# Scores first in each pair, row maxima sent first, three PSUM copies moved to ScalarE

**Trace summary.** How to read it: one execution, slowest core, us unless ns; L and a number is a source line. 1 busy time by engine, 2 the same in 40 slices (tenths; PEclk the granted TensorE clock), 3 DMA queues, 4 the chain that set the end, 5 groups by cost and what they waited for, 6 DMA issues and landing times.

```text
span 1274.0 us, 41173 instructions
## 1 busy us (share of the span) xinstructions
PE 1039.8 (82%) x17952; PEld 501.6 (39%) x17952; DVE 906.8 (71%) x1760; ACT 798.8 (63%) x882; POOL 450.1 (35%) x411
## 2 busy tenths in 40 slices
PE   2588878888887888878888788888878888788896
PEld 1234334343443434335343353434434343343434
DVE  8767686776777667686666867767777686867772
ACT  1358566674756657566575666757576585666764
POOL 4353251514415143250532506234162433515121
PEclk9699999999999999989989999998999899999999
DMA  1853647345274452645426464462745435373440
GB/s 53 163 105 70 125 83 149 72 96 100 61 151 87 95 94 63 139 87 108 96 56 131 87 120 85 86 121 67 150 87 106 94 73 126 79 139 68 92 86 11
DMA packets 114172, 122.96 MB, mean 97 GB/s; under 512 B 19053, under 2 KB 80877, under 8 KB 113886
## 3 DMA queue, kind: packets, MB, share of 16 engines
q1 hardware_dynamic: 113994, 120.33, 46.9%
HBM read 10.24 MB, written 4.19 MB: 11 GB/s over the span
## 4 chain that ended last, share of the span: by engine, by line
DVE 41%; PE 32%; SPq 10%; POOL 6%; issue 5%; ACT 4%; DMA 2%; DVEq 0%; ACTq 0%; POOLq 0%
DVE mx L681 17%; DVE gated L704 8%; SPq L315 5%; ACT arena L534 4%; SPq L323 3%; PE c_bank L927 3%; PE u_bank L956 3%; PE u_bank L844 3%; PE ring L940 3%; PE s_bank L883 3%; PE ring L905 3%; PE u_bank L850 2%; DVE v_dg L671 2%; DMA q_st<-m_parts 2%; DVE xn L606 2%
## 5 line engine op out<-in xcount | busy, mean ns | idle before, releaser
L549 ACT ACTIVATE arena<-ring 128x1024 f32<-128x1024 f32 x512 | 498.1, 1021 | 368.1 <-PE ring L905 368.0
L455 POOL TENSOR_TENSOR gated<-gated 128x512 f32<-128x512 f32 x128 | 174.2, 1361 | 592.5 <-DVE gated L704 591.3
L905 PE MATMUL ring<-t_st,w_st 99*32 99x512 bf16 x4096 | 279.4, 388 | 0.0
L534 ACT ACTIVATE arena<-ring 128x1024 f32<-128x1024 f32 (+1 forms) x256 | 218.0, 927 | 59.8 <-PE ring L940 59.6
L681 DVE TENSOR_REDUCE mx<-s_bank 128x1 f32<-128x512 f32 (+1 forms) x256 | 159.1, 622 | 100.3 <-PE s_bank L883 97.0
L905 PEld LDWEIGHTS ring<-t_st,w_st 99*32 99x32 bf16 x4096 | 113.2, 98 | 197.7 <-issue 117.4
L681 DVE TENSOR_REDUCE mx<-c_bank 128x2 f32<-128x384 f32 (+1 forms) x384 | 165.6, 459 | 0.0
L940 PE MATMUL ring<-q_st,k_st 64*64 64x64 bf16 (+2 forms) x4096 | 98.3, 218 | 68.5 <-DMA q_st<-m_parts 35.4
L917 PE MATMUL g_bank<-arena,weights 128*32 128x512 f32 x1024 | 144.3, 637 | 0.0
L917 PE MATMUL u_bank<-arena,weights 128*32 128x512 f32 x1024 | 138.1, 612 | 0.0
L940 PEld LDWEIGHTS ring<-q_st,k_st 64*64 64x64 bf16 x4096 | 68.0, 108 | 138.7 <-ACT arena L534 80.3
(11 more groups left out here) (115 smaller groups left out, 1336.8 us busy)
## 6 DMA issues: line engine op xcount, KB each, us to landing
gated<-gates SPq DMA_DIRECT2D x256, 256.0 KB, 5.4
t_st<-t_parts SPq DMA_DIRECT2D x96, 128.0 KB, 4.7
q_st<-q_parts SPq DMA_DIRECT2D x96, 128.0 KB
k_st<-k_parts SPq DMA_DIRECT2D x96, 128.0 KB, 2.5
xt<-in_x SPq DMA_DIRECT2D x16, 256.0 KB, 4.8
y<-in_x SPq DMA_DIRECT2D x16, 256.0 KB, 3.0
out<-y SPq DMA_DIRECT2D x16, 256.0 KB, 5.6
q_st<-m_parts SPq DMA_DIRECT2D x192, 4.0 KB, 2.3
```

What stands on the lines that cost most here:

```text
L455: nc.gpsimd.tensor_tensor(gated[:, 2 * j, :], gated[:, 2 * j, :], gated[:, 2 * j + 1, :], ALU.add).then_inc(halves_added, 1)
L534: nc.scalar.activation(prob_half[g // 4][:, g % 4, at:at + UNIT_WIDTH[n]], src, ACT.Exp).then_inc(prob_ready, 1)
L549: nc.scalar.activation(hid[:, gi % G_RING, :, :], ring[:, gi % 2, :, :], ACT.Gelu).then_inc(hid_ready, 1)
L905: ins = mm(ring[32 * q:32 * (q + 1), gi % 2, a, :], w1_st[:, t * P + 32 * q:t * P + 32 * (q + 1)], t_st[p][:, h, :], start=True, stop=True)
```

**Old kernel.**

| | before |
|---|---|
| median of 3 runs | 1273.54 us (1269.55 to 1276.46) |
| profiled execution, its own time | 1276.1 us |
| span of the trace | 1274.0 us |
| TensorE matmul (PE) busy | 1039.8 us (82%) |
| VectorE (DVE) busy | 906.8 us (71%) |
| ScalarE (ACT) busy | 798.8 us (63%) |
| GpSimd (POOL) busy | 450.1 us (35%) |
| mean granted TensorE clock | 0.952 |
| chain that ended last | DVE 41%, PE 32%, SyncE's queue 10%, POOL 6%, issue 5%, ACT 4%, DMA 2% |

**Task.**

```python
xn = layernorm(x)
# attention: 16 heads of 8, blocks of 64 tokens
q, k, v = xn @ Wq + bq, xn @ Wk + bk, xn @ Wv + bv      # split into heads
out0 = softmax(q[block 0] @ k.T * scale) @ v            # first block sees all keys
outw = softmax(q[block i] @ k[blocks i-1, i, i+1].T * scale) @ v
attn = concat(out0, outw) @ Wo + bo
# experts: 8 heads of 16, 16 experts of 64 hidden units, top 2
t = (xn @ Wm + bm) split into heads
w = softmax(t @ expert_emb); topw, topi = top_k(w, 2)
eo = gelu(t @ W1 + b1) @ W2 + b2                        # for every expert
ffn = (sum of topw * eo[topi]) @ Wo + bo
return x + attn + ffn
```

**Modification.** In each pair TensorE runs the score chunks ahead of the work beside, and VectorE takes the maxima ahead of its share of that work. SyncE issues the six transfers of the second half of the maxima ahead of the restacking of k and the load of y (it was behind both). The copies of t, of the second attention half (o_sb, group 1) and of the transposed output (oT) go from VectorE to ScalarE, each behind a named GELU group.

```diff
--- before.py
+++ after.py
@@ -109,9 +109,9 @@
         beside.update({TURN_XN: "xn", PROJ_T: "t", PROJ_Q: "q", PROJ_K: "k", LOGITS: "logits"})
     order = ["att1"] if with_out else []
     for i in range(PAIRS):
+        order += [("ch", 2 * i), ("ch", 2 * i + 1)]
         if i in beside:
             order.append(beside[i])
-        order += [("ch", 2 * i), ("ch", 2 * i + 1)]
         if i >= LAG:
             order.append(("sec", i - LAG))
     return order
@@ -341,9 +341,12 @@
                 sp.dma_start(y[:, :, :], x_rows[b]).then_inc(xr_in, 16)
                 y_s.up(16)
 
-            def softmax_phase(p, more):
+            def softmax_phase(b, p, more):
                 uses.phase(uses_of_softmax(more))
                 place_max(1, p)
+                if more:
+                    restack_k(1 - p)
+                load_y(b)
                 if more:
                     spread_gates()
 
@@ -362,8 +365,6 @@
                 place_max(0, p)
                 if early:
                     restack_q(1 - p)
-                    restack_k(1 - p)
-                load_y(b)
                 ring_s.up(GROUPS + 2 * NG)
 
             def prologue():
@@ -394,7 +395,7 @@
                 gelu_phase(0, 0, False, True, True)
 
             def body(b, p, more, more2, more3):
-                softmax_phase(p, more)
+                softmax_phase(b, p, more)
                 if more:
                     gelu_phase(b + 1, 1 - p, True, more2, more3)
                 else:
@@ -514,6 +515,18 @@
                 act.wait_ge(u_free, logits_free)
                 nc.scalar.activation(pz[:, :], z[:, :], ACT.Exp).then_inc(pz_ready, 1)
 
+            def take_t():
+                act.wait_ge(u_full, uses.full("t"))
+                nc.scalar.activation(t32[:, :], u_bank[:, :], ACT.Identity, bias=bias3[:, 2:3]).then_inc(u_free, 1)
+
+            def take_o1():
+                act.wait_ge(g_full, uses.full("att1"))
+                nc.scalar.activation(o_sb[:, 1, :], g_bank[:, :], ACT.Identity).then_inc(g_free, 1)
+
+            def take_oT():
+                act.wait_ge(g_full, uses.full("back"))
+                nc.scalar.activation(oT[:, :], g_bank[:, :], ACT.Identity).then_inc(g_free, 1)
+
             def take_q():
                 act.wait_ge(g_full, uses.full("q"))
                 nc.scalar.activation(q32[:, :], g_bank[:, :], ACT.Identity, bias=bq_scaled[:, :],
@@ -548,8 +561,14 @@
                         act.wait_ge((u_full, g_full)[n % 2], uses.full(("sec", n)))
                     nc.scalar.activation(hid[:, gi % G_RING, :, :], ring[:, gi % 2, :, :],
                                          ACT.Gelu).then_inc(hid_ready, 1)
+                    if with_out and gi == 2 * max(ATTEND_AT) + 1:
+                        take_o1()
+                    if with_out and gi == 2 * TURN_BACK:
+                        take_oT()
                     if early and gi == 2 * TURN_XN:
                         take_xnT()
+                    if early and gi == 2 * PROJ_T:
+                        take_t()
                     if early and gi == 2 * PROJ_Q:
                         take_q()
                     if early and gi == 2 * PROJ_K:
@@ -570,6 +590,10 @@
                 softmax_phase(more)
                 if more:
                     gelu_phase(True, more2)
+                else:
+                    uses.phase(USES_LAST)
+                    take_o1()
+                    take_oT()
 
             over_batches(prologue, body)
 
@@ -605,10 +629,6 @@
                 for j in range(NT):
                     nc.vector.tensor_scalar(xn[:, j, :], xt[:, j, :], mean_var[:, j, 0:1], rstd[:, j:j + 1],
                                             ALU.subtract, ALU.mult).then_inc(xn_ready, 1)
-
-            def take_t():
-                dve.wait_ge(u_full, uses.full("t"))
-                nc.vector.tensor_scalar(t32[:, :], u_bank[:, :], bias3[:, 2:3], None, ALU.add).then_inc(u_free, 1)
 
             R = NT * FH
 
@@ -704,10 +724,9 @@
                 nc.vector.scalar_tensor_tensor(gated[:, n, :], banks[at][:, :], b2col[:, n % 2:n % 2 + 1],
                                                gated[:, n, :], ALU.add, ALU.mult).then_inc(free[at], 1)
 
-            def take_o(grp):
-                at = place(f"att{grp}")
-                dve.wait_ge(full[at], uses.full(f"att{grp}"))
-                nc.vector.tensor_copy(o_sb[:, grp, :], banks[at][:, :]).then_inc(free[at], 1)
+            def take_o0():
+                dve.wait_ge(u_full, uses.full("att0"))
+                nc.vector.tensor_copy(o_sb[:, 0, :], u_bank[:, :]).then_inc(u_free, 1)
 
             def normalise_o(grp):
 
@@ -719,10 +738,6 @@
                 nc.vector.tensor_tensor(o_tok[:, :, HALF * grp:HALF * (grp + 1)].rearrange("p j (k d) -> p j k d", d=AD),
                                         heads[:, :, :, 0:AD], recip.unsqueeze(3).broadcast_to([P, NT, 8, AD]),
                                         ALU.mult).then_inc(free[at], 1)
-
-            def take_oT():
-                dve.wait_ge(g_full, uses.full("back"))
-                nc.vector.tensor_copy(oT[:, :], g_bank[:, :]).then_inc(g_free, 1)
 
             def finish():
                 dve.wait_ge(residual_ready, res_s.up())
@@ -746,32 +761,26 @@
                 if more:
                     route_gates()
                     take_gates()
-                take_o(0)
+                take_o0()
 
             def gelu_phase(with_out, early):
                 gates_s.up(32)
                 uses.phase(uses_of_gelu(with_out, early))
                 for i in range(PAIRS):
+                    take_max(2 * i)
+                    take_max(2 * i + 1)
                     if with_out and i == TURN_O0:
                         normalise_o(0)
                     if with_out and i == TURN_O1:
                         normalise_o(1)
                     if i == VALUES:
                         take_v()
-                    if with_out and i == TURN_BACK:
-                        take_oT()
                     if with_out and i == OUT:
                         finish()
-                    if early and i == PROJ_T:
-                        take_t()
                     if i == MAX0:
                         take_mT(0)
                     if early and i == LOGITS:
                         take_logits()
-                    take_max(2 * i)
-                    take_max(2 * i + 1)
-                    if with_out and i == max(ATTEND_AT):
-                        take_o(1)
                     if early and i == STATS:
                         norm_stats()
                     if early and i == NORM:
@@ -1050,13 +1056,13 @@
                     elif with_out:
                         pe.wait_ge(prob_ready, prob_s.at(-1))
                     hidden(2 * i, p)
-                    beside(i, with_out, early)
                     if with_out and i == 0:
                         attend(1, ATTEND_AT[i])
                     if i == 0:
                         pe.wait_ge(q_in, q_in_s.up(16 * (NTERM + 2)))
                         pe.wait_ge(k_in, k_in_s.up(16 * NTERM))
                     score_chunks(i, p)
+                    beside(i, with_out, early)
                     if with_out and i > 0 and i in ATTEND_AT:
                         attend(1, ATTEND_AT[i])
                     if i >= LAG:
```

**After the run.**

| | before | after |
|---|---|---|
| median | 1275.0 us (1269.55 to 1277.25, 4 runs) | 1183.71 us (1170.11 to 1184.16, 4 runs) |
| span of the trace | 1274.0 us | 1182.4 us |
| PE busy | 1039.8 us (82%) | 1030.7 us (87%) |
| DVE busy | 906.8 us | 877.1 us |
| ACT busy | 798.8 us | 821.9 us |

What follows compares the result with a forecast made beforehand. TensorE was taken as busiest in the GELU phase (46.83 of 55 us), idling largely for banks VectorE frees. 1.7 + 2.6 = 4.3 us per batch, times 15, is 65; 1273.5 less 65 is 1209 us, range 1175 to 1248 (8 in 10).

Steps and rivals of the forecast that it cites:

- The direction: Whole kernel: faster by over 0.5% at 0.88, within 0.5% at 0.07, slower at 0.05.
- The maxima's transfers: Start of the softmax phase: issuing the maxima's transfers ahead of k and y saves TensorE 1.7 us per batch.
- a small wait for the transfers: Start of the softmax phase: transfers end near 647.2, TensorE had come to them at 647.0, so a small wait stays.
- The order in a pair: GELU phase: scores ahead fill TensorE's bank waits and VectorE reduces while work beside runs; 2.6 us back per batch.
- Of the 8.2 us of idle time I expect 2.6 back per batch: GELU phase: of TensorE's idle time, 55 less 46.83 us, 2.6 us per batch returns.
- two large waits: GELU phase: TensorE idles 40.3 us ahead of the logits and 25.3 ahead of the turn back, 4.4 us per batch.
- The copies: GELU phase: three copies leave VectorE, which gates the banks, for ScalarE, 22.8 us free; no separate size given.
- my strongest rival: GELU phase: ScalarE's copies queue behind GELU groups, gated products free banks later; gains lost, 1288 us; slower had 0.05.
- gated products coming later: GELU phase, part of the rival: gated products, behind the work beside on VectorE, free their banks later; no separate size.

**Why the prediction held, and which term was mis-sized.**

The main cause of the measured outcome, 1275.0 to 1183.71 us, is the new order in a pair: scores ahead of the work beside on TensorE together with the maxima first on VectorE. That order alone took the kernel from 1279.52 to 1191.28 us (ratio 0.9322), and the GELU phase from 56.27 to 50.35 us at full clock.

- **The direction, and where.** The prediction was for 1209 us, in a range of 1175 to 1248, with the gain in the GELU phases' waits for a bank and in the wait for the transferred maxima. Both waits shrank or went, and 1183.71 us lies in the range, 25 us below the middle. That it does is partly luck: with the copies put back on VectorE the changed kernel took 1171.24 us, just under the range, so a term of the wrong sign made up for part of one that was too small.
- **The maxima's transfers: right in kind, near in size partly by luck.** I had put 1.7 us per batch, 25 us in all, on sending them first. That order alone took 1250.77 us against 1279.52, 29 us less; added to the order in a pair it took the kernel from 1191.28 to 1171.24, 20 us. TensorE's 35.4 us of waiting for these transfers went, and the exponentials of ScalarE took over as the limit (27.5 to 46.6 us of waiting for them). The prediction allowed for a small wait for the transfers and not for this one. In waits of TensorE the order thus gave 16 us, 1.1 per batch; some 13 us more, by an estimate, came from TensorE's clock, which was full in 14 of 15 softmax phases in that run against 6 before (a phase takes 17.52 us at full clock, and 19.18 with a slower stretch), and on which the prediction had put nothing.
- **The order in a pair: the term that was mis-sized.** The step was "Of the 8.2 us of idle time I expect 2.6 back per batch", from the scores filling the waits and VectorE's maxima running beside the other work. It measured 5.9 us per batch at full clock (56.27 to 50.35) with this order alone. I had named both mechanisms, but the only prices beside them were two large waits, for the logits and for the turn back, and the 2.6 was worked out from neither. With the new order these two fell from 65.6 to 32.4 us in all, 2.2 us per batch. The other 3.7 us came from the rest of the phase, such as the pair in which t is projected. The timelines show that the maxima left a chain that ran through each pair with work beside: projection 1.13, copy 0.67, maxima 1.26, gated product 0.89 us, each up to the start of the next, and then the next projection (the times are those of the pair of t). That pair went from 3.95 to 3.21 us, which is TensorE's own work without a gap. The bound to reckon with was that work: 47.3 us in a phase of 56.3.
- **The copies: wrong in sign.** I had counted it in favour that three copies leave VectorE, "which gates the banks", for an engine with room. Alone they gave 1.0031 (0.9969 to 1.0092), and with them put back on VectorE the changed kernel had 0.9152 against 0.9264 (the intervals just overlap) and 50.36 us against 50.95 for a GELU phase at full clock. In the old order the copy of t did stand on the path, and moving the copies alone shortened that pair from 3.95 to 3.64 us. But ScalarE came later to the copy of the second attention half, and TensorE's wait for it rose from 6.9 to 19.1 us over the run, which used the gain up. In the new order the pair of t takes 3.21 us with either engine's copy, and only the cost is left: TensorE's wait for the attention half was 12.9 us, and 1.6 us with VectorE's copy. That was the milder half of my strongest rival, ScalarE's copies in line behind GELU groups; its other half, gated products coming later, did not happen, since the maxima stand beside the projection and not in front of the gated product.
- **The two halves need each other.** With TensorE's order alone the kernel took 1276.45 us against 1279.94, and with VectorE's alone 1295.51. The prediction said this of neither. With one alone, VectorE idles 1.42 or 1.62 us in the pair of t, waiting for the projection or for the scores behind it; with both, 0.36 us.

The Trainium skill, "Perfetto Trace Analysis", section "Matmuls", says that independent groups of matmuls should rotate through PSUM banks so that one group's evacuation overlaps the next group's matmuls. The traces agree and add a condition: the banks rotated here before the change too, and the overlap came only when VectorE's list had the maxima in the place where TensorE's had the projection. The Trainium skill, "TensorEngine Tiling (Array Packing)", section "PSUM Bottleneck", advises using both ScalarE and VectorE for PSUM evacuation. Here both engines evacuated before the change already, and moving three more evacuations to ScalarE gained nothing (1.0031): what the pair of t won, TensorE lost in waiting for the copy of the attention half.

**What to carry to other kernels.**

When two engines hand banks to each other in fixed lists, write down the loop from one handover to the next and ask which pieces of it need not be there; the floor is the busiest engine's own work, and a wait's length in the profile says little about how much a shorter loop gives back. Change the order on both sides together: here each side alone gave -3.5 and +15.6 us, and both -88. Work moved off an engine with a large share of the chain gains nothing if the piece moved is not what the next engine waits for; it can even cost, because it then stands in the other engine's list. Ask of each piece by itself: here the copy of t won 0.3 us per batch, the copy of the attention half lost 0.8, and only the sum shows in the time.

**What the runs showed of the hardware.**

TensorE's clock fell for a few microseconds in many phases, in one kernel in some batches and not in others. Here are two softmax phases of the kernel after at the same piece of work. A line is start us, us, engine, line, operation [idle before]; a line with a colon is a window: its length, the busy time of TensorE, its weight loads, VectorE, ScalarE and GpSimd, TensorE's granted clock, the DMA share and GB/s.

```profile
605.12 0.42 PE L946 MATMUL ring<-q_st,k_st 64*64 64x128 bf16 x20 [1.11 <-ACT arena L547]
...
606.21 3.41 PE L933 MATMUL c_bank<-gated,weights 128*32 128x512 f32 x16
```

```profile
606.00:607.00 1.00, 1.00 (x12) 0.24 (x10) 0.96 (x2) 1.00 (x2) 0.89 (x1) 0.50 0.40 115
```

```profile
748.76 0.42 PE L946 MATMUL ring<-q_st,k_st 64*64 64x128 bf16 x20 [1.10 <-ACT arena L547]
...
749.72 1.95 PE L933 MATMUL c_bank<-gated,weights 128*32 128x512 f32 x16
```

```profile
750.00:751.00 1.00, 1.00 (x12) 0.16 (x8) 0.97 (x2) 0.96 (x2) 0.55 (x1) 1.00 0.87 262
```

After the same short waits, 1.11 and 1.10 us and then 0.18 us in both, the granted clock went to 0.50, that is 1.2 GHz, in the first phase, and stayed at 1.00, 2.4 GHz, in the second. The 16 matmuls of the combination that follow took 3.41 us at the lower level and 1.95 us at the full one. Such stretches cost about 1.6 us a phase, and their number differs between kernels (in 22 of 29 phases in the middle of the run of the kernel after, in 13 with the copies put back on VectorE), so phases are compared at the same granted clock here. What decides in which batch the clock falls is left open.
